# Twenty tiles of a last stage's input taken in during the pass before it, and the stage's loop written out by pairs

## What was changed

Four things change.

1. SP takes in tiles by pairs (1 MB of `expert_out` and 256 KB of x for two tiles) into ten pair slots. Eight lie in `big`, each over the records of eight blocks of the second pass; two lie in `phase`. A pair for slots 0 to 7 is issued in the second pass, behind the DLT load of block j = 12, 20, ..., 60 and then once more at the end, when `b_p` says that the eight blocks there have been read. Slots 8 and 9 are loaded when the pass is through. The other 15 pairs wait for DVE to finish the pair ten before (`f_o`).
2. For this SP waits for all stores of `expert_out` (`s_ys`) ahead of the pass's first DLT load; before, that wait stood behind the pass. DVE waits for the same stores in both kernels.
3. The output slots move to the tile `node_tiles`, eight in place of four. Old semaphores are used again for the pair slots.
4. The last stage of SP, DVE and ACT is written out: no loops, and constant addresses.

```diff
-        y_in = UN[:, 0:U * EXPERTS * D].rearrange("p (u e n) -> p u e n", u=U, e=EXPERTS)
-        x2_in = UN[:, 4096:4096 + U * D].rearrange("p (u n) -> p u n", u=U)
-        o_sb = UN[:, 5120:5120 + U * D].rearrange("p (u n) -> p u n", u=U)
+        FW = (EXPERTS + 1) * D
+        PAIRS, RP = -(-NBIN // 2), g2.NT * REC // (2 * FW)
+        FS = RP + 6144 // (2 * FW)
+        def pair_in(p):
+            k = p % FS
+            a = R[:, k * 2 * FW:(k + 1) * 2 * FW] if k < RP else UN[:, (k - RP) * 2 * FW:(k - RP + 1) * 2 * FW]
+            return (a[:, 0:2 * D].rearrange("p (u n) -> p u n", u=2),
+                    a[:, 2 * D:2 * FW].rearrange("p (u e n) -> p u e n", u=2, e=EXPERTS))
+        PG = 2 * FW // (GB * REC)
+        pair_of = lambda p: range(2 * p, min(2 * p + 2, NBIN))
...
+        o_sb = tiles[:, 0:8 * D].rearrange("p (u n) -> p u n", u=8)
...
+            def final_in(p):
+                at, n = 2 * p * P, len(pair_of(p))
+                x2_in, y_in = pair_in(p)
+                sp.dma_start(x2_in[:, 0:n, :], X2[at:at + n * P, :].rearrange("(u p) n -> p u n", p=P)).then_inc(f_in[p % FS], 16)
+                sp.dma_start(y_in[:, 0:n, :, :], Y[at:at + n * P, :]
+                             .rearrange("(u p) (e n) -> p u e n", p=P, e=EXPERTS)).then_inc(f_in[p % FS], 16)
+
             sp.wait_ge(a_r, g2.NT)
+            for j in range(4):
+                sp.wait_ge(s_ys[j], 16 * (EXPERTS * RES // 4))
             for j in range(RB):
                 if j >= 2:
                     sp.wait_ge(b_ot, j - 1)
                 sp.dma_start(DB[j % 2], DLT[j * GB * P:(j + 1) * GB * P].partition_broadcast(P)).then_inc(b_db[j % 2], 16)
-
+                if j >= PG + 4 and (j - 4) % PG == 0:
+                    sp.wait_ge(b_p, j - 4)
+                    final_in((j - 4) // PG - 1)
+            for p in range((RB - 5) // PG, RP):
+                sp.wait_ge(b_p, PG * (p + 1))
+                final_in(p)
 
             sp.wait_ge(b_ot, RB)
             sp.wait_ge(b_o, RB)
-            for j in range(4):
-                sp.wait_ge(s_ys[j], 16 * (EXPERTS * RES // 4))
...
+            for p in range(RP, FS):
+                final_in(p)
+            for p in range(FS, PAIRS):
+                sp.wait_ge(f_o, 2 * (p - FS) + 2)
+                final_in(p)
...
+            for u in range(NBIN):
+                rows = P if u < NBIN - 1 else LAST
+                act.wait_ge(f_o, u + 1)
+                act.dma_start(out[u * P:u * P + rows, :], o_sb[0:rows, u % 8, :]).then_inc(f_st[u % 8], 16)
...
-            vec.sem_inc(f_o, U)
...
+            for p in range(PAIRS):
+                x2_in, y_in = pair_in(p)
+                vec.wait_ge(f_in[p % FS], f_in_base[p % FS] + 32 * (p // FS + 1))
+                for u in pair_of(p):
+                    if u >= 8:
+                        vec.wait_ge(f_st[u % 8], 16 * (u // 8))
```

More of the change, by code:

```diff
@@ L163, in build @@
         y_sb = UN[:, 3072:3072 + 4 * D].rearrange("p (s n) -> p s n", s=4)
-        y_in = UN[:, 0:U * EXPERTS * D].rearrange("p (u e n) -> p u e n", u=U, e=EXPERTS)
-        x2_in = UN[:, 4096:4096 + U * D].rearrange("p (u n) -> p u n", u=U)
-        o_sb = UN[:, 5120:5120 + U * D].rearrange("p (u n) -> p u n", u=U)
+        FW = (EXPERTS + 1) * D
[6 more added lines that the diff above has]
+                    a[:, 2 * D:2 * FW].rearrange("p (u e n) -> p u e n", u=2, e=EXPERTS))
+        assert 2 * FW % (GB * REC) == 0
+        PG = 2 * FW // (GB * REC)
+        pair_of = lambda p: range(2 * p, min(2 * p + 2, NBIN))
         for g in (g1, g2):
@@ L306, in build @@
         s_ex, s_sx, s_gate = sem("s_ex"), sem("s_sx"), sem("s_gate")
-        f_in = [sem(f"f_in{u}") for u in range(U)]
+        assert FS == 10
+        f_in = s_at + s_ys + [sem(f"f_in{p}") for p in range(2)]
         f_c, f_o = sem("f_c"), sem("f_o")
         s_zd, s_lm, s_lane = sem("s_zd"), sem("s_lm"), sem("s_lane")
-        f_st = [sem(f"f_st{u}") for u in range(U)]
+        f_st = [sem(f"f_st{u}") for u in range(8)]
         RT = g2.NT // G
@@ L349, in build @@
         xtile = lambda u: acc[:, u * D:(u + 1) * D]
-        CH = ROWS // 512
+        f_in_base = [16 * len(range(h, GROUPS, 4)) for h in range(4)] + [16 * (EXPERTS * RES // 4)] * 4 + [0, 0]
         NG = g1.NT // G
@@ L1125, in _ @@
             nc.scalar.activation(sc[1][:, :, :], sc[2][:, :, :], ACT.Exp).then_inc(s_sx, 1)
[L1128 to L1137, removed]
+            for u in range(NBIN):
+                rows = P if u < NBIN - 1 else LAST
+                act.wait_ge(f_o, u + 1)
+                act.dma_start(out[u * P:u * P + rows, :], o_sb[0:rows, u % 8, :]).then_inc(f_st[u % 8], 16)
+            for h in range(8):
+                act.wait_ge(f_st[h], 16 * len(range(h, NBIN, 8)))
         @block.vector
@@ L1716, in _ @@
             ch.step(v.tensor_tensor(gate[:, :].rearrange("p (t e) -> p t e", e=EXPERTS), sc[2][:, :, :], c4(o1), ALU.mult))
-            vec.sem_inc(f_o, U)
[L1721 to L1726, removed]
-                for e in range(EXPERTS):
[L1728 to L1732, removed]
+            for p in range(PAIRS):
[4 more added lines that the diff above has]
+                        vec.wait_ge(f_st[u % 8], 16 * (u // 8))
+                lc = Counter(vec, f_c, base=2 * p * (EXPERTS - 1))
+                for e in range(EXPERTS):
+                    for u in pair_of(p):
+                        other = x2_in[:, u % 2, :] if e == 0 else o_sb[:, u % 8, :]
+                        ins = v.scalar_tensor_tensor(o_sb[:, u % 8, :], y_in[:, u % 2, e, :],
+                                                     gate[:, u * EXPERTS + e:u * EXPERTS + e + 1], other, ALU.mult, ALU.add)
                         if e < EXPERTS - 1:
@@ L1737, in final @@
                     lc.wait()
[L1739 to L1745, removed]
 _INS = ['x', 'src', 'dst', 'L0_gnn_W1', 'L0_gnn_b1', 'L0_gnn_W2', 'L0_gnn_b2', 'L0_ffn_W_gat',
```

## The program it belongs to

```python
# block 1: two graph convolutions on the layer-normed x
x = x + gcn(relu(gcn(layernorm(x), W1, b1)), W2, b2)

# block 2: a graph attention layer gives each node a gate over 4 experts
x_n    = layernorm(x)
h      = x_n @ W_gat                                    # 4 heads x 4 experts
e      = leaky_relu(a_src[src] + a_dst[dst], 0.2)       # per edge and head
ee     = exp(e - segment_max(e, dst)[dst])
alpha  = ee / (segment_sum(ee, dst)[dst] + 1e-16)
agg    = segment_sum(h[src] * alpha, dst) + b_gat
scores = (layernorm(agg) * gamma + beta).mean over heads
g      = softmax over the top 2 of the 4 scores, 0 elsewhere
for ei in range(4):
    hh  = gelu(x_n @ W1[ei] + b1[ei])
    out = out + g[:, ei] * (hh @ W2[ei] + b2[ei])
x = x + out
```

## Where the time went without the edit

| | us |
|---|---|
| median of three timed runs (5251.65 to 5257.34) | 5252.97 |
| the profiled execution's own time | 5240.06 |
| its span, first to last instruction | 5238.3 |
| second attention pass | about 4665 to 5067.8 |
| gate chain | 5067.8 to 5094.97 |
| last stage, to the last STT | 5094.97 to 5234.02 |
| last store, to the end | 5234.02 to 5238.3 |

### Its profile

The page is one execution under the profiler, slowest core; times in us unless marked ns, Lnnn a source line. Parts: engine busy times, 40 slices in busy tenths (PEclk is TensorE's granted clock), DMA queues, the critical chain, the costliest instruction groups (busy, mean ns, idle before and its releaser), DMA issues.

```text
span 5238.3 us, 87605 instructions
## 1 busy us (share of the span) xinstructions
PE 4162.6 (79%) x23918; PEld 2647.3 (51%) x23918; DVE 3565.2 (68%) x8820; ACT 1620.1 (31%) x4219; POOL 3508.6 (67%) x3320
## 2 busy tenths in 40 slices
PE   7789947888888878888888875888998988887750
PEld 3567834444444445444444445555565555556640
DVE  7788845666666666777677758666666666666666
ACT  0778932333333323333333321112112111122220
POOL 3888866777777764777777771777777776644420
PEclk9999978999999999999999985999999999985555
DMA  1200015333333343333333344222222238852228
GB/s 29 51 2 2 2 21 155 96 93 96 93 95 95 95 86 102 97 98 98 98 98 98 98 93 120 54 49 52 49 48 52 49 51 45 45 71 89 93 67 273
DMA packets 252560, 405.69 MB, mean 77 GB/s; under 512 B 76512, under 2 KB 167070, under 8 KB 252312
## 3 DMA queue, kind: packets, MB, share of 16 engines
q0 software_dynamic: 127488, 229.95, 23.6%
q1 hardware_dynamic: 88476, 140.24, 8.3%
q10 hardware_dynamic: 36348, 32.38, 1.8%
HBM read 342.66 MB, written 59.22 MB: 77 GB/s over the span
## 4 chain that ended last, share of the span: by engine, by line
POOL 51%; issue 19%; PE 8%; DMA 3%; DVE 3%; SPq 0%; DVEq 0%; ACT 0%; POOLq 0%; ACTq 0%
POOL phase L540 32%; POOL big L576 19%; PE ps L883 3%; PE ps L891 3%; DMA phase<-gcn_table,gcn_tables 1%; DMA phase<-expert_out 1%; PE ps L715 1%; PE ps L739 1%; PE ps L672 1%; DVE phase L1730 1%; DMA big<-gat_table,gat_tables 1%; DVE big L1311 1%; DVE big L1321 0%; PE ps L706 0%; DMA gcn_table<-big 0%
## 5 line engine op out<-in xcount | busy, mean ns | idle before, releaser
L540 POOL DMA_INDIRECT phase<-gcn_table,gcn_tables x1664 | 1758.9, 1057 | 619.6 <-issue 498.3
L739 PE MATMUL ps<-phase 128*128 128x256 f32 x3328 | 1069.2, 418 | 256.8 <-DMA phase<-gcn_table,gcn_tables 246.5
L576 POOL DMA_INDIRECT big<-gat_table,gat_tables x1072 | 1011.6, 944 | 368.9 <-issue 359.8
L672 PE MATMUL ps<-node_tiles 128*128 128x512 f16 (+1 forms) x6144 | 1104.6, 314 | 162.9 <-ACT node_tiles L917 110.5
L917 ACT ACTIVATE node_tiles<-node_tiles,late 128x128 f16<-128x128 f16 x2048 | 709.9, 393 | 1551.9 <-DVE node_tiles L1247 1549.1
L1381 DVE TENSOR_TENSOR big<-big,ps 128x256 f32 x1664 | 696.1, 418 | 519.4 <-PE ps L739 430.9
L672 PEld LDWEIGHTS ps<-node_tiles 128*128 128x128 f16 x6144 | 510.1, 97 | 726.4 <-ACT node_tiles L917 240.5
L1567 DVE TENSOR_REDUCE red<-ps 128x4 f32<-128x512 f32 x1072 | 725.6, 687 | 213.0 <-PE ps L821 211.9
L739 PEld LDWEIGHTS ps<-phase 128*128 128x128 f32 x3328 | 526.8, 192 | 555.5 <-issue 296.6
L1246 DVE TENSOR_SCALAR node_tiles<-iota,late 128x1072 f16<-128x1072 f16 x1024 | 565.0, 552 | 210.9 <-PE ps L672 157.8
L531 POOL DMA_INDIRECT gcn_scattered<-big x416 | 542.4, 1304 | 209.2 <-issue 209.2
(11 more groups left out here) (276 smaller groups left out, 4067.0 us busy)
## 6 DMA issues: line engine op xcount, KB each, us to landing
phase<-gcn_table,gcn_tables POOLq DMA_INDIRECT x1664
expert_out<-phase ACTq DMA_DIRECT2D x196, 128.0 KB, 1.8
phase<-expert_out SPq DMA_DIRECT2D x49, 512.0 KB, 5.2
phase<-ffn_in_t SPq DMA_DIRECT2D x48, 512.0 KB
phase<-gat_dlo_rows SPq DMA_DIRECT2D x34, 512.0 KB, 3.6
big<-gat_table,gat_tables POOLq DMA_INDIRECT x1072
big<-gat_dlo_rows SPq DMA_DIRECT2D x33, 512.0 KB, 3.3
gcn_table<-big SPq DMA_DIRECT2D x14, 896.0 KB, 4.4
```

Source lines behind the costliest of these rows:

```text
L540: pool.indirect_dma_start(out=msg[t % RING], out_offset=None, in_=table[:, :], in_offset=bass.IndirectOffsetOnAxis(ap=g.idx[:, t:t + 1], a ...
L576: pool.indirect_dma_start(out=gat_rows[:, t, :], out_offset=None, in_=TR[:, :], in_offset=bass.IndirectOffsetOnAxis(ap=g2.idx[:, t:t + 1], ...
L672: last = mm(to, g.oh_lo[0:g.EP, k, j, :], g.oh_hi[0:g.EP, k, at:at + w], start=False, stop=False, skip_group_check=True)
L739: last = mm(PS[6 + k // 2 % 2][:, half:half + D], SC[:, h % 2, k, :], msg[slot], start=True, stop=True, skip_group_check=True)
```

## Forecast, written ahead of the run

The last stage was taken to be bound by load latency, with DVE second and DMA third. 42.6 us of waits and 8.6 of loop pace, 51.2 together, off 5252.97 gave 5202 us; range 5190 to 5216.

## Timing with the edit

The kernel now needs 0.94% less time.

The changed kernel takes 5204.53 us (median of three runs, 5202.34 to 5209.24), where 5202 was forecast and the kernel before takes 5252.97: 48.4 us less, a ratio of 0.9906 [0.9887, 0.9926] (in brackets, here and below, the 95% interval). It was timed again on two other occasions beside the kernel before: 5190.21 against 5244.07, 0.9901 [0.9886, 0.9916], and 5187.62 against 5243.06, 0.9900 [0.9884, 0.9917]. The profiled execution has a time of 5202.34 and a span of 5200.2 us.

A forecast was written before the change was run, and what follows sets the result against it.

The forecast's parts named there:

- Latency, not rate: Last stage: DVE waits on the loop of four slots, 42.6 us for `expert_out`, not on DMA's rate.
- with DVE second and DMA third: Last stage before the change: order of the bounds behind latency, DVE's work ahead of DMA's rate.
- The gain of 51.2, from 42.6 and 8.6: Last stage: 42.6 us of waits on DMA and 8.6 us of the loop's slower pace go away.
- the floor: DVE's last stage with all inputs at hand: 87.8 us, at 3.57 us a pair, in place of 139.05.
- DMA's rate, 384 GB/s: Loads behind the gates run at 384 GB/s; the last lands at 5164.6, 16 us before DVE needs it.
- The rivals at 271 and 245 GB/s: Last stage: DMA still waited for at 271 (5213 us, chance 0.07), or pair loads slower at 245 (5223 us, 0.05).
- Slow pairs: Rival: loads by pairs, rows 512 KB apart in DRAM, run at 245 GB/s; gain 30, 5223 us, chance 0.05.
- Cost of the pass: 0: Second pass: eight pair loads delay neither SP's queue nor PE; bounds 1.5 us by register loads, 27 us at the far end.
- The start of the pass, 0 to 1 us: SP's earlier wait for `expert_out` stores delays the second pass's start by 0 to 1 us, taken as 0.
- Waits for stores: 0: Last stage: DVE never waits for output stores of the pair four before; a store lands in 4.7 us.
- The tail: Behind DVE's end stays the last store, 5234.02 to 5238.3, as before.
- Gain taken from the median: The gain of 51.2 us is taken from the timed median 5252.97, not the profiled execution's 5240.06, giving 5202 us.

The follow-up runs named there:

- e_two_slots: The changed kernel with two pair slots in place of ten, both filled in the gate chain, no loads in the pass: 5223.65 us, 0.9964 of before.
- e_after_gates: The changed kernel with its first ten pairs asked for only when DVE is through with the gates: 5202.53 us, 0.9926 of before.
- e_written_out: The kernel before with the three loops of its last stage written out and nothing else: 5233.29 us, 0.9986 of before.
- e_pass_x4: The changed kernel with seven of the pairs loaded in the second pass loaded four times, 27.5 MB more: 5191.87 us, 0.9910 of before.
- e_gate_chain: The changed kernel without loads in the second pass, all ten pairs asked for when the pass is through: 5189.00 us, 0.9900 of before.
- e_pool_share: The changed kernel with five of the 25 pairs of the last stage computed by GpSimd: 5197.02 us, 0.9912 of before.

## Looking back

### Why the prediction was right, step by step

**Latency, not rate.** Right, and shown from three sides: e_two_slots brings the waits back by the number of slots, e_after_gates shows that the rate alone would have allowed 105 us, and e_written_out that the code without the slots gives 7.2 of the 50. Only the order behind the latency, "with DVE second and DMA third", was wrong: with all tiles behind the gates the rate comes second (105.1 us to the end) and DVE third (91.4). DVE became the bound because twenty tiles moved ahead of the gates. The sum didn't use that order.

**The gain of 51.2, from 42.6 and 8.6.** The stage measures 87.1 where the floor was put at 87.8; a pair takes 3.54, not 3.57. From the first one-hot to the end 51.5 us are gained. The two terms are not independent, however: written out alone, the second gave 7.2 in the medians (4.7 in the stage of its profile: 134.4 in place of 139.05), and the waits grew meanwhile. Their sum holds only where the depth is there too.

**DMA's rate, 384 GB/s.** Slightly low: 398 over 58 us. DMA falls to the stores' rate between 5172 and 5174, some 64 us behind the gates (forecast: 69.6), and DVE needs the last tile at 5193.81: 20 us to spare, where the working said 16. The rivals at 271 and 245 GB/s are refuted.

**Slow pairs.** The two rows of one partition lie 512 KB apart, and the pair loads ran at 398 GB/s together with the stores. The Trainium skill's 207 GB/s for partitions 512 KiB apart in DRAM (DMA: Bandwidth & Descriptors, "Latency and other measured facts") did not show; as the prediction read it, the rule speaks of the pitch between partitions, and no run here gives a case of that.

**Cost of the pass: 0.** Right, 394.0 against 394.1 us, PE's "issue" 103.0 as before, register loads 1104 ns in the median against 1107. The working had bounded it at 1.5 and 27 us; e_pass_x4 shows that even 27.5 MB more cost less than can be read.

**The start of the pass, 0 to 1 us.** From the last store of `expert_out` (4679.94) to the first one-hot it is 7.19 us, before 4673.70 - 4666.51 = 7.19: 0. **Waits for stores: 0**, though a store now lands in 5.7 us in place of 4.7. **The tail**: 5200.2 - 5195.86 = 4.3, as before.

**Gain taken from the median.** It gave 5202 for 5204.53. That the number came so close is in part luck: the medians of the three occasions gained 48.4, 53.9 and 55.4 us, and the 51.2 lies among them. Taking the gain from the median was right for this occasion, whose level was some 10 us above that of the profiled execution; on the later ones the 5188.9 worked out from that execution would have been the better number (5190.21 and 5187.62). Runs with the same code up to the second pass reached it anywhere between 4669.1 and 4687.1. What sets this level was not looked into.

**What the prediction did not ask** is whether loading during the pass is needed. It is not: e_gate_chain has the same gain with the loads in DMA's idle time behind the pass.

### What to carry to other kernels

Where an engine waits for loads while DMA runs in bursts, count the slots before the bytes: here, with all tiles loaded behind the gates, ten pair slots held DMA at 401 GB/s where four tile slots had 271 on the mean. A stretch of 27 us with an idle DMA ahead of the stage was enough to fill the slots early, and with both the 42.6 us of waits were gone. Then see what bounds next: first DVE's products, and once TensorE had taken a quarter of them, the loads. Share an engine's work with one that doesn't slow it, which a single row of mean durations shows.

### What the runs showed of the hardware

VectorE's products get slower beside GpSimd's work, and by how much depends on GpSimd's operation. (Whether GpSimd is slowed too, no run shows.) Two short stretches of e_pool_share, grouped by line: first GpSimd scaling by a column, then GpSimd adding two tiles.

```profile
L644 POOL TENSOR_SCALAR big<-big,gate 128x256 f32<-128x256 f32 x5 | 5.6, 1131 | 0.0
L1789 DVE SCALAR_TENSOR_TENSOR node_tiles<-big,gate,node_tiles 128x256 f32<-128x256 f32 x7 | 4.0, 607 | 0.1
L1789 DVE SCALAR_TENSOR_TENSOR node_tiles<-big,gate 128x256 f32<-128x256 f32 x3 | 1.6, 546 | 0.0
...
L1789 DVE SCALAR_TENSOR_TENSOR node_tiles<-big,gate,node_tiles 128x256 f32<-128x256 f32 x5 | 4.2, 872 | 0.1
L650 POOL TENSOR_TENSOR node_tiles<-big,node_tiles 128x256 f32<-128x256 f32 x4 | 3.3, 841 | 0.2
```

Beside the scaling a product takes 546 to 607 ns, beside the addition 872, about as long as the addition itself (841): the two seem to take turns. When GpSimd was through, a product took 483 again. The Trainium skill (SBUF — State Buffer, "SBUF: two separate sides") says that a VectorE operation with two inputs in SBUF and a GpSimd operation that reads SBUF lock each other out for the whole instruction. The addition's rows agree; beside the scaling, ten products ran in the time of five GpSimd instructions, so there VectorE was not held for as long as the profile draws a GpSimd instruction.
